# Causal mask of the peak scores added by TensorE instead of VectorE

### What is the reference?

```python
scores = jnp.einsum('bhtd,bhsd->bhts', q, k) * scale
causal = jnp.tril(jnp.ones((T, T), dtype=bool))
scores = jnp.where(causal, scores, NEG_INF)
attn = jax.nn.softmax(scores, axis=-1)
y = jnp.einsum('bhts,bhsd->bhtd', attn, v)
e = v[:, :, 1:, :] - y[:, :, :-1, :]
...
return merge(y) @ W_proj + merge(y2) @ W_proj
...
x = x + _L0_attn_ref(xn, ...) + _L0_ffn_ref(xn, ...)
```

### Which lines change?

The additive mask of the peak scores moves from VectorE to TensorE. GpSimd builds two selection matrices (`seek`) and a 64-column mask in fp16 during the projection stage. For each diagonal unit TensorE runs two more matmuls on the head's own 64 rows that accumulate the mask into the last 128 keys of each piece; the last one signals VectorE. VectorE then takes one plain maximum for each unit, over one piece or two. Units are paired anew, as the pieces of a unit must now be equally wide: 12 diagonal units per cell instead of 10, still of 16 pieces. The durations in the model that orders TensorE's work are changed accordingly, so its order is made anew.

```diff
-        self.mask_qk = sb("mask_qk", [P, CH])
+        self.seek = [sb(f"seek{i}", [P, P], FP16) for i in range(2)]
+        self.mask_qk = sb("mask_qk", [P, HROWS], FP16)
...
+            def selected(tile, keep, fill, base, step, channels):
+                width = tile.shape[-1]
+                return nc.gpsimd.affine_select(out=tile, in_=tile, compare_op=keep, fill=fill, base=base,
+                                               pattern=[[step, width]], channel_multiplier=channels)
+
+            def halves_of(tile, lower, offset):
+                yield selected(lower, ALU.not_equal, MASK_HALF, offset, -1, 1)
+                yield selected(lower, ALU.is_ge, 0.0, HROWS - 1, 0, -1)
+                yield selected(tile, ALU.not_equal, MASK_HALF, offset - HROWS, -1, 1)
+                yield selected(tile, ALU.is_ge, 0.0, -HROWS, 0, 1)
+                yield nc.gpsimd.tensor_tensor(tile, tile, lower, ALU.add)
+
             def make_masks():
                 steps = [0]
...
+            def make_seek():
+                steps = [0]
+
+                def done(op):
+                    steps[0] += 1
+                    op.then_inc(first.sought, 1)
+                    pool.wait_ge(first.sought, steps[0])
+
+                for tile in (*first.seek, first.mask_qk, first.pick_lower, first.mask_upper):
+                    done(nc.gpsimd.memset(tile[:, :], 0.0))
+                for op in halves_of(first.seek[0][:, :], first.pick_lower[:, :], -1):
+                    done(op)
+                done(nc.gpsimd.memset(first.pick_lower[:, :], 0.0))
+                for op in halves_of(first.seek[1][:, :], first.pick_lower[:, :], HROWS - 1):
+                    done(op)
+                for row in (0, HROWS):
+                    done(selected(first.seek[1][:, 0:HROWS], ALU.not_equal, MASK_HALF, -row, 0, 1))
+
+                lower, upper = first.mask_qk[:, :], first.mask_upper[:, :]
+                done(selected(lower, ALU.is_gt, -MASK_HALF, 0, -1, 1))
+                done(selected(lower, ALU.is_ge, 0.0, HROWS - 1, 0, -1))
+                done(selected(upper, ALU.is_gt, -MASK_HALF, -HROWS, -1, 1))
+                done(selected(upper, ALU.is_ge, 0.0, -HROWS, 0, 1))
+                done(nc.gpsimd.tensor_tensor(lower, lower, upper, ALU.add))
+                assert steps[0] == first.SEEK_STEPS
...
                     nc.gpsimd.memset(as_pairs(first.q[:, :, :]), 0.0).then_inc(first.q_cleared, 1)
+                if c == 1:
+                    make_seek()
 
...
         c, _ = cells[g]
 
         def diagonal(i, h):
-            if i == 1:
-                return [(i, h - SHARE, c, 0), (i, h, c, CH // 2)] if h >= SHARE else []
-            if i == 0:
-                return []
-            return [(i, h, c, 0)] + ([(0, h, c, P * (i + 1))] if i == 2 else [])
+            if i >= TPC // 2:
+                return [(i, h, c, 0)]
+            return [(i, h - SHARE, c, 0), (i, h, c, P * (i + 1))] if h >= SHARE else []
 
         found = []
         for i in range(TPC):
...
-        REDUCE_COLUMN, REDUCE, MASKED_REDUCE, REDUCED = 1 / 960, 0.065, 0.075, 0.084
+        REDUCE_COLUMN, REDUCE, REDUCED, MASKED = 1 / 960, 0.092, 0.084, 0.05
         NEGATED, TURNED, ROWS_THERE = 0.62, 0.20, 2.9
...
-                    for i, h, seg, at in unit:
-                        t += self.REDUCE_COLUMN * width(g, i, seg)
-                        t += self.MASKED_REDUCE if seg == cells[g][0] else self.REDUCE
+                    t += self.REDUCE + self.REDUCE_COLUMN * sum(width(g, i, seg) for i, h, seg, at in unit)
                     self.reducing = t
...
+                if unit[0][2] == cells[g][0]:
+                    self.half[x] += self.MASKED
                 self.peak_ready.append(self.half[x] + self.READ)
...
                         wd = width(g, i, seg)
                         last = nc.tensor.matmul(slot[w % SLOTS][:, at:at + wd],
                                                 qst[c % BUFS][rows_of(h), column(n, h), P * i:P * (i + 1)],
-                                                kst[seg][rows_of(h), column(n, h), 0:wd], start=True, stop=True)
+                                                kst[seg][rows_of(h), column(n, h), 0:wd],
+                                                start=(at == 0), stop=not diag)
+                    if diag:
+                        if w == first_unit[0]:
+                            pe.wait_ge(first.sought, first.SEEK_STEPS)
+                        pieces = slot[w % SLOTS][:, 0:len(unit) * wd].rearrange("p (x k) -> p x k", k=wd)
+                        for part in range(2):
+                            keys = slice(P * i + HROWS * part, P * i + HROWS * (part + 1))
+                            last = nc.tensor.matmul(pieces[:, :, keys], first.seek[part][rows_of(h), :],
+                                                    first.mask_qk[rows_of(h), :].unsqueeze(1).to_broadcast(
+                                                        [HROWS, len(unit), HROWS]), start=False, stop=(part == 1))
                     last.then_inc(peak_scored, 1)
 
                 def turn(w):
...
 
                         dve.wait_ge(nmax_done, START + (g - 1) * NEGATE)
                     dve.wait_ge(peak_scored, START + w + 1)
-                    for i, h, seg, at in unit:
-                        wd = width(g, i, seg)
-                        column_of = TPC * (PAIR * (h % SHARE) + h // SHARE) + i
-                        src, dst = slot[w % SLOTS][:, at:at + wd], pmax[g % 2][:, column_of, seg:seg + 1]
-                        if seg == cells[g][0]:
-                            dve.sem_inc(gate, 1)
-                            last = nc.vector.tensor_tensor_reduce(out=sums[w % SLOTS][:, at:at + wd], in0=src,
-                                                                  in1=mask_qk[:, CH - wd:CH],
-                                                                  scale=1.0, scalar=LOWEST, op0=ALU.add, op1=ALU.max,
-                                                                  accum_out=dst)
-                        else:
-                            last = nc.vector.tensor_reduce(dst, src, AX.X, ALU.max)
-                    last.then_inc(peak_read, 1)
+                    i, h, seg, _ = unit[0]
+                    wd, a = width(g, i, seg), PAIR * (h % SHARE) + h // SHARE
+                    nc.vector.tensor_reduce(
+                        pmax[g % 2][:, :, :].rearrange("p (a i) s -> p a i s", i=TPC)[:, a:a + len(unit), i, seg],
+                        slot[w % SLOTS][:, 0:len(unit) * wd].rearrange("p (x k) -> p x k", k=wd), AX.X, ALU.max
+                        ).then_inc(peak_read, 1)
 
 
                 def negate(g):
```

More of the change, by code:

```diff
@@ L5 @@
 FP32 = mybir.dt.float32
-BF16 = mybir.dt.bfloat16
 FP16 = mybir.dt.float16
@@ L37 @@
 MA_K, SLOPE, EPS = 0.02, 0.02, 1e-5
-MASKED = -1.0e30
 MROWS = 2 * D
@@ L111 @@
         "early_den_done", "early_y_done", "early_e_done", "early_added")
-    MASK_STEPS = 7 + 2 + 5 + 2 + 1 + 5 + 4
+    MASK_STEPS = 6 + 1 + 5 + 2 + 1 + 5 + 4
+    SEEK_STEPS = 3 + 2 + 5 + 1 + 5 + 2 + 5
     def __init__(self, nc, ctx):
@@ L143, in __init__ @@
         self.mrow = [sb(f"mrow{i}", [QH * TPC, HALVES, P], FP16) for i in range(2)]
-        self.sums = [sb(f"sums{i}", [P, CH], BF16) for i in range(SLOTS)]
         self.q_loaded, self.k_loaded = sem("q_loaded0"), sem("k_loaded0")
@@ L150, in __init__ @@
         self.consts = sem("a_consts")
+        self.sought = sem("sought")
         self.filled = sem("filled")
@@ L667, in done, with select, both_halves @@
                     pool.wait_ge(first.consts, steps[0])
[L669 to L675, removed]
+                def select(*what):
+                    done(selected(*what))
+                def both_halves(tile, lower, offset):
+                    for op in halves_of(tile, lower, offset):
+                        done(op)
+                for tile in (first.ident, *first.pick, first.pick_lower, first.mask_kq, first.mask_upper):
                     done(nc.gpsimd.memset(tile[:, :], 0.0))
                 select(first.ident[:, :], ALU.not_equal, 1.0, 0, -1, 1)
[L678 to L685, removed]
                 both_halves(first.pick[0][:, :], first.pick_lower[:, :], 1)
@@ L896, in attention_stage @@
     PAIR = QH // SHARE
-    LOWEST = -3.0e38
     cells = [(c, n) for c in range(CPB) for n in range(NQ)]
@@ L1256, in attention_stage @@
         early_e = [sb(f"early_e{i}", [P, C]) for i in range(2)]
-        pmax, nmax, npart, mrow, sums = first.pmax, first.nmax, first.npart, first.mrow, first.sums
-        ident, mask_qk = first.ident, first.mask_qk
+        pmax, nmax, npart, mrow = first.pmax, first.nmax, first.npart, first.mrow
+        ident = first.ident
         def ps(name, shape):
@@ L1384, in peak @@
                     pe.wait_ge(peak_read, START + w - SLOTS + 1)
+                    diag = unit[0][2] == c
                     for i, h, seg, at in unit:
```

### What does the profiler show before the change?

The page is one execution under the profiler, slowest core; times in us unless marked ns, Lnnn a source line. Parts: engine busy times, 40 slices in busy tenths (PEclk is TensorE's granted clock), DMA queues, the critical chain, the costliest instruction groups (busy, mean ns, idle before and its releaser), DMA issues. The chain is left out here.

```text
span 524.2 us, 10948 instructions; the slowest of 8 cores (520.7 to 524.2 us)
## 1 busy us (share of the span) xinstructions
PE 482.4 (92%) x4108; PEld 193.7 (37%) x4108; DVE 437.5 (83%) x1155; ACT 321.1 (61%) x411; POOL 69.1 (13%) x115
## 2 busy tenths in 40 slices
PE   3999797999999999999998998998998999997996
PEld 1566352344233333232322313223223224346885
DVE  3985898999999999999999999999999992114773
ACT  2474424556576677978676675886886878970000
POOL 1742005011110100300000000000101002111322
PEclk9999996999999999999999999999999999996999
DMA  7669707100234000026040000001201003200011
GB/s 198 203 161 165 231 8 113 30 22 23 53 51 63 22 22 2 21 37 86 13 151 2 0 2 2 1 1 43 81 1 42 2 0 103 82 1 1 12 33 42
DMA packets 28167, 27.84 MB, mean 53 GB/s; under 512 B 3537, under 2 KB 27346, under 8 KB 28114
## 3 DMA queue, kind: packets, MB, share of 16 engines
q1 hardware_dynamic: 24770, 22.42, 18.2%
q10 hardware_dynamic: 2704, 2.62, 2.3%
q0 software_dynamic: 640, 2.10, 1.0%
HBM read 16.52 MB, written 10.49 MB: 52 GB/s over the span
## 5 line engine op out<-in xcount | busy, mean ns | idle before, releaser
L1613 ACT ACTIVATE prob<-score 128x1024 f32<-128x1024 f32 (+3 forms) x320 | 269.8, 896 | 86.2 <-PE score L1418 42.9
L1666 DVE TENSOR_REDUCE pmax<-slot 128x1 f32<-128x512 f32 x384 | 239.6, 681 | 3.9 <-PE slot L1387 3.3
L1387 PE MATMUL slot<-kst,qst 64*128 64x512 f16 (+3 forms) x640 | 174.3, 354 | 12.7 <-DVE pmax L1661 5.7
L1441 PE MATMUL acc<-prob,val 128*17 128x512 f32 (+3 forms) x1280 | 149.4, 538 | 0.2 <-ACT yt L1598 0.2
L1418 PE MATMUL score<-qst,kst 64*128 64x512 f16 (+3 forms) x640 | 144.2, 353 | 5.3 <-DMA qst<-mrow 2.6
L1661 DVE CUSTOM_DVE_ANT_0 sums<-slot,mask_qk 128x256 bf16<-128x256 f32 (+3 forms) x256 | 112.0, 485 | 6.6 <-PE slot L1387 3.9
L1387 PEld LDWEIGHTS slot<-kst,qst 64*128 64x128 f16 x640 | 47.6, 94 | 178.9 <-DVE pmax L1666 115.5
L1418 PEld LDWEIGHTS score<-qst,kst 64*128 64x128 f16 x640 | 36.4, 94 | 38.3 <-ACT prob L1613 26.4
L1425 PE MATMUL score<-mask_kq,pick 64*128 64x64 f16 x512 | 41.1, 192 | 0.0
L1425 PEld LDWEIGHTS score<-mask_kq,pick 64*128 64x128 f16 x512 | 32.6, 96 | 10.3 <-issue 0.7
L1441 PEld LDWEIGHTS acc<-prob,val 128*17 128x17 f32 x1280 | 21.6, 95 | 36.1 <-issue 30.5
(11 more groups left out here) (155 smaller groups left out, 355.1 us busy)
## 6 DMA issues: line engine op xcount, KB each, us to landing
qst<-q_scratch SPq DMA_DIRECT2D x24, 128.0 KB, 5.7
kst<-k_scratch SPq DMA_DIRECT2D x18, 128.0 KB, 4.7
xn_scratch<-xn SPq DMA_DIRECT2D x4, 512.0 KB, 8.7
q_scratch<-part SPq DMA_DIRECT2D x8, 256.0 KB, 3.3
k_scratch<-part SPq DMA_DIRECT2D x8, 256.0 KB, 3.3
y_scratch<-yt POOLq DMA_DIRECT2D x8, 256.0 KB, 2.4
x_all<-x_in SPq DMA_DIRECT2D x3, 512.0 KB, 8.5
earlier<-y_scratch SPq DMA_DIRECT2D x3, 512.0 KB, 4.4
```

The source lines that it names most:

```text
L1387: last = nc.tensor.matmul(slot[w % SLOTS][:, at:at + wd], qst[c % BUFS][rows_of(h), column(n, h), P * i:P * (i + 1)], kst[seg][rows_of(h), ...
L1441: last = nc.tensor.matmul(acc[PAD * h:PAD * h + VW, cut(c, j):CH], val[:, j, VW * (QH * n + h):VW * (QH * n + h + 1)], p[:, h % 2, 0:wd], ...
L1613: nc.scalar.activation(prob[(2 * b + half) % (2 * PROBS)][:, :, 0:wd], score[r % 2][:, :, 0:wd], ACT.Exp, scale=by).then_inc(exp_done, 1)
L1666: last = nc.vector.tensor_reduce(dst, src, AX.X, ALU.max)
```

### How long did it take before?

| what | us |
|---|---|
| median of 3 runs | 529.2 (527.22 to 530.71) |
| profiled execution, span of its slowest core | 524.2 (cores 520.7 to 524.2) |
| TensorE busy | 482.4 (92%) |
| VectorE busy | 437.5 (83%) |
| ScalarE busy | 321.1 (61%) |
| maxima of units off the diagonal, VectorE | 239.6 in 384 instructions |
| masked maxima, VectorE | 112.0 in 256 instructions, and 21.1 in 256 reads of the accumulator |

### Faster or slower?

The edit cost 1.1% of the run time.

The kernel with the change takes 535.23 us, the median of five runs (533.78 to 544.92), beside 529.76 us for the kernel before: a ratio of 1.0109, 95% interval 1.0059 to 1.0158. It is slower by 1.1%.

A forecast was written before the change was run, and what follows sets the result against it. VectorE was taken to bound the kernel where the change acts. Saved fixed parts of 4.8 us against 2.5 us of added waits gave -2.3 us, so 527 us, range 520.5 to 533.5.

The forecast's parts named there:

- VectorE's own gain: VectorE's diagonal maxima: 12 instructions for 16 drop four fixed parts per cell, 0.3 us, in 16 cells 4.8 us saved.
- the added waits: First chunk's four cells, 48 diagonal units: VectorE waits for mask matmuls, 2 us (4.6 at worst), plus 0.5 us for slot exchanges.
- two extra slot exchanges per cell: Peak-score slots between TensorE and VectorE: the new units' extra exchanges were put at 0.5 us in all.
- holes only among the first cells: VectorE idles only from 78 to 105 us (busy 23.54 of 27 us); later matmuls are mostly hidden.
- The named way to slower: Short units empty three slots faster; some 60 of 192 wait 0.19 us each, 11.4 us, ending at 536; slower over 1%: 0.17.

### Why was the prediction wrong?

It forecast 527 us, a little faster; measured were 535.23 us against 529.76 us, 1.1% slower, outside its range of 520.5 to 533.5 us.

**Main cause.** TensorE's work is put in a fixed order by a model of the engines' durations, and the change raised the model's fixed price of a plain maximum from 0.065 to 0.092 us. Plain maxima of 512 columns follow each other at 0.598 us, which is 512 / 960 plus 0.065. With the higher price the model holds VectorE to be busy longer than it is, and lets TensorE do, or wait for, other work ahead of the next peak unit (the raw scores whose maximum VectorE takes); VectorE runs dry. The starts in the traces show the new order: with only this price raised in the kernel before, 321 of the 640 matmuls of peak units stand behind more score and product matmuls, and 2 behind fewer; between the change with the old price and the change as it is, 499 and 14. With this one constant put back the kernel took 527.81 us beside 527.35 us for the one before (ratio 1.0021, 0.9993 to 1.0049) instead of 1.0109, and with this one constant put into the kernel before, it alone made that kernel slower by 1.5% (535.44 us beside 527.54 us). The second cause is the new pairing of the diagonal units: with the mask on TensorE and the old price, the kernel took 1.0021 times the time of the one before with 12 units per cell, and 0.9929 times with 10. How much of that is the shorter units, and how much the order made anew for them, was not separated.

One such wait in the trace of the kernel after, in its last cell (start, us, engine, line, operation, idle time before it and its releaser):

```profile
410.23 0.61 PE L1458 MATMUL score<-qst,kst 64*128 64x512 f16 x4 [1.06 <-DMA qst<-mrow]
410.46 0.09 PEld L1417 LDWEIGHTS slot<-kst,qst 64*128 64x128 f16 x1
410.67 0.38 PE L1417 MATMUL slot<-kst,qst 64*128 64x512 f16 x1
...
411.09 1.35 DVE L1697 TENSOR_REDUCE pmax<-slot 128x1 f32<-128x512 f32 x2 [0.56 <-PE slot L1417]
```

TensorE has stood for 1.06 us at scores whose rows have not landed, and the next peak unit stands behind them in the order; VectorE, done with its slots, is idle for 0.56 us until that unit comes. The kernel before has a wait at this place too, of 0.36 us, and then one of 0.16 us; with only the price raised in it they are 0.58 and 0.38 us (one and the same core in both):

```profile
401.38 3.68 DVE L1666 TENSOR_REDUCE pmax<-slot 128x1 f32<-128x512 f32 x6 [0.36 <-PE slot L1387]
405.22 4.96 DVE L1666 TENSOR_REDUCE pmax<-slot 128x1 f32<-128x512 f32 x8 [0.16 <-PE slot L1387]
```

```profile
407.39 3.25 DVE L1666 TENSOR_REDUCE pmax<-slot 128x1 f32<-128x512 f32 x5 [0.58 <-PE slot L1387]
411.02 5.64 DVE L1666 TENSOR_REDUCE pmax<-slot 128x1 f32<-128x512 f32 x9 [0.38 <-PE slot L1387]
```

From 112 to 430 us the score matmuls wait for such rows for 2.1 us in the kernel before and for 4.0 us with only the price raised (core 0 of each). But this kind of wait is not the whole loss: with the whole change it is 2.4 us, and 0.7 us with the whole change at the old price. The Trainium skill, page "TensorE: Matmul & The Clock Gate", section "Step-by-step: what each phase is for", says that matmuls stay in program order and that only weight loads are pulled ahead. The trace agrees: the matmul of line 1417, which needs no row of that transfer, starts at 410.67 us, after the scores at 410.23 us.

**Right: VectorE's own gain is small.** The forecast said that a masked piece costs about the same per column as a plain maximum, and that only fixed parts go: 4.8 us. Measured were 7.3 us (work of the maxima 335.4 us before, 328.1 us after). A masked piece has a fixed part of 0.078 us and a plain maximum one of 0.066 us, where the forecast had taken 0.075 us for both; so 16 x 0.078 - 12 x 0.066 = 0.46 us per cell instead of 0.3. VectorE also bounds most of this part: the weight loads of the peak scores wait for it for 141.6 us from 112 to 440 us even after the change.

**Right in sign: the move of the mask is a gain.** Alone, with the old units and the old price, it made the kernel faster by 0.7% (524.12 us beside 527.54 us), where the forecast for the whole change was a gain of 2.3 us. That the sizes are near is in part luck. VectorE's work fell by 5.2 us there (14 maxima per cell for 16 pieces), but the length from its first maximum to its last negation by only 0.8 us, as waits behind the maxima (2.3 us) and behind its other instructions (2.0 us) grew; another 2.0 us came from TensorE's clock in the last stage (see the last section), which the forecast had not reckoned with. The mask's small matmuls were mostly hidden then: VectorE waited 1.1 us behind them from 112 to 430 us.

**Wrong: the added waits.** The step that failed reads "I put it at 2 us, and 0.5 us more for two extra slot exchanges per cell", 2.5 us in all, with the waits for mask matmuls in the first chunk's cells alone. VectorE's idle time behind the maxima grew by 12.1 us, in all four chunks (2.6, 4.0, 4.3 and 6.1 us became 5.3, 6.7, 7.5 and 9.5). The first chunk's 2.7 us are near the 2 us; what failed is the rest, which was put at almost nothing because VectorE was held to have holes only among the first cells. The trace of before already had more idle time behind the maxima in each later chunk than in the first. The forecast also took TensorE's order as given, while the diff made a new one from a price that the trace of before contradicts: even the forecast's own reading of a plain maximum, a fixed 0.075 us, lies under 0.092 us. And it priced the new units as two exchanges of a slot, at 0.5 us in all, for which it gave no row; alone, in the kernel before, they cost 8.6 us of the 366.7 us from the first maximum to the last negation, and 1.4% of the kernel's time (534.05 us beside 527.35 us).

**The named way to slower was not the cause.** It had short units and mask matmuls keep some 60 units waiting for 11.4 us, to end at 536 us. The time is near, but mostly for another reason; the new units have a share in it. The mask matmuls are not what made the kernel slower: without any of them the new units waited as well, and with them, but with the old price and the old units, the kernel was faster. In each of three pairs of kernels that differ in who adds the mask, the one with TensorE has the shorter stretch from first maximum to last negation. The mask matmuls are not free either: with twice as many of them, in an order made for one set, that stretch grew by 8.5 us, from 372.1 to 380.6 us. What the first set costs by itself was not measured.

What stays open: the price changes the whole order of TensorE's work, so the runs show what the constant costs, in three pairs of kernels that differ in it alone (7.8, 4.9 and 4.3 us from first maximum to last negation), and that peak units come later in the order; which of the moved units cost the time, only single waits show. A new order is not slower as such: with only the mask moved the order is new as well, and the kernel is faster. Whether a price below 0.065 us, or a dearer one for the mask matmuls, would make a better order was not run.

### What carries over to other kernels?

Where a program orders an engine's work from a table of durations, a change to that table is a change to the kernel: compare each constant with start-to-start times in the trace before believing it, and time it alone. Here one price, 27 ns above the measured one, cost more than the move of the mask gained. When a change has several parts, time each part by itself before judging it; doubling a suspected cost shows that it can hurt, and only taking it away shows that it did.

### What did the runs show of the hardware?

The length of an instruction in the trace is not its cost. A plain maximum of 512 columns is shown for 0.681 us and costs 0.598 us back to back; the fused maximum with its separate read of the accumulator costs only 0.012 us more than a plain one of the same width.

In the profiled execution of the change all eight cores show a granted clock of 0.81, between the levels of 1.2 and 2.4 GHz, in the projection stage, from about 46 to 62 us: for 15.2 us on each of cores 0 to 3 (die 0), and for 8.1 to 9.3 us on each of cores 4 to 7 (die 1). Its stretch from 52 to 78 us, and the same one of the kernel that differs from it in the model's price alone:

```profile
52.00:78.00 26.00, 23.89 (x123) 14.83 (x121) 17.37 (x32) 9.23 (x16) 0.00 (x0) 0.92 0.50 135
```

```profile
52.00:78.00 26.00, 23.87 (x143) 14.49 (x141) 20.03 (x37) 9.64 (x16) 0.00 (x0) 1.00 0.47 128
```

No other profile of this study shows it, the one with the mask matmuls twice included, and there the first maximum starts at 64.1 to 64.8 us (medians of the cores), as in the kernel before, instead of 68.3 us. So nothing ties it to the change; whether the other timed executions of the change had it is not known, as only one was profiled. (The 0.81 that the kernel before shows from 78 to 105 us is something else, a mean: 10.2 us of those 27 us are at 0.5, the rest at 1.) The Trainium skill, page "TensorE: Matmul & The Clock Gate", section "Seeing it yourself", tells of a limiter that holds a whole die at 13/16 of the clock, 81.2 per cent. The trace agrees in the level, and in its equal length on the cores of die 0; on die 1 the length is 8.1 us on two cores and 9.3 us on the other two.

In the last stage the cores differ by how long they show a granted clock of 0.5 (1.2 GHz). With only the mask moved, two cores of one execution show a mean of 0.91 and of 1.00 from 470 to 490 us:

```profile
470.00:490.00 20.00, 17.37 (x283) 14.87 (x281) 13.46 (x27) 1.15 (x3) 4.47 (x7) 0.91 0.01 3
```

```profile
470.00:490.00 20.00, 16.51 (x288) 14.11 (x292) 14.23 (x30) 1.15 (x3) 4.96 (x7) 1.00 0.02 6
```

From the last negation to the end the first takes 90.3 us and the second 88.6 us: 3.4 us at the lower level cost 1.7 us. In that kernel five of eight cores have no such stretch between 470 and 490 us, in the kernel before one; that is 2.0 us of its gain (medians 88.8 and 90.8 us) that the maxima do not explain. Why these cores kept the higher clock was not tested.
